# Attention in half steps, with layer 0's keys and values projected first

### What does this kernel compute?

```python
def attention(query, key, value, mask):            # query (4, 512, 256), 16 heads of 16
    q, k, v = query @ Wq.T + bq, key @ Wk.T + bk, value @ Wv.T + bv
    scores = jnp.einsum('bhqd,bhkd->bhqk', q, k) / sqrt(16)
    scores = jnp.where(mask == 0, -inf, scores)    # layer 0 only
    out = jnp.einsum('bhqk,bhkd->bhqd', softmax(scores), v)
    return out.transpose(0, 2, 1, 3).reshape(B, S, 256) @ Wo.T + bo
x = x + tanh(g_xattn[l]) * attention(layernorm(x), ctx, ctx, mask)
```

### What was edited?

A unit is cut into eight half steps instead of four steps. Each half step has one `G` pair, one `F` pair, then one k-tile of weighing (even ones) or a small block (odd ones). `Q` of later batches and `O` are split in halves (`Q0`, `O0` come first), and `O` uses the small work's bank. Layer 0's keys (`kc`) and values (`vc`) of all four batches are projected in the opening, partly among the 16 first pairs, into buffers that lie in `pt` and beyond it; batches 2 and 3 have their values stored to DRAM and loaded again. The first exponentials wait for these stores. The opening takes the statistics of batch 0 first and those of the others later. Some loads are reordered, layer 1's weights come during layer 0's first batch.

```diff
 BESIDE = {
-    (0, 0): [("nm", 0, 1)],
-    (0, 1): [("Q", 1, 0)],
-    (0, 2): [("K", 1, 0)],
+    (0, 1): [("nm", 0, 1)],
+    (0, 2): [("Ta", -1, 0)],
     (0, 3): [("on", -1, 3)],
-    (1, 0): [("nm", 0, 2)],
-    (1, 1): [("on", 0, 0), ("V", 1, 0)],
+    (0, 5): [("Q0", 1, 0)],
+    (0, 7): [("Q", 1, 0)],
+    (1, 1): [("nm", 0, 2)],
     (1, 2): [("Ta", -1, 1)],
-    (1, 3): [("K", 1, 1)],
...
-def step_pairs(b, u, k):
-
-    f = first_pairs(*ahead(b, u))[2 * k:2 * k + 2] if ahead(b, u) else [None, None]
-    return [x for pr in range(HP) for x in (("G", b, u, k, pr), f[pr]) if x]
+OPENING = [("kc", 0, 0), ("kc", 0, 1), ("Tx", 0, 0), ("vc", 0, 0), ("Tx", 0, 1), ("vc", 0, 1), ("Q", 0, 0), ("kc", 1, 0), ("Q", 0, 1),
+           ("kc", 1, 1), ("vc", 1, 0), ("vc", 1, 1)]
+AMONG = {1: ("kc", 2, 0), 3: ("kc", 2, 1), 5: ("vc", 2, 0), 7: ("vc", 2, 1), 9: ("nm", 0, 0), 10: ("kc", 3, 0), 11: ("Tx", 1, 0), 12: ("kc", 3, 1),
+         13: ("Tx", 1, 1), 14: ("vc", 3, 0), 15: ("vc", 3, 1)}
...
+def body(b, u, h):
+    return [second_pair(b, u, h)] + ([ahead(b, u, h)] if ahead(b, u, h) else []) + beside(b, u, h)
...
+        early = [arena[:, pt_at + i * KD * S:pt_at + (i + 1) * KD * S].rearrange("p (k n) -> p k n", k=KD) for i in range(3)]
+        c_bufs = [cT_b] + early
+        k_more = arena[:, pt_at + 3 * KD * S:pt_at + 5 * KD * S].rearrange("p (k c n) -> p k c n", k=KD, c=2)
...
                 for b in range(NB):
-                    for u, k in STEPS:
-                        for name in step_pairs(b, u, k):
-                            if name[0] == "G":
-                                second(name)
-                            else:
-                                first(name)
-                        if k == 2:
-                            weigh(b, u, 0)
-                            weigh(b, u, 1)
-                        elif k == 0 and (b or u):
-                            before = (b, u - 1) if u else (b - 1, NU - 1)
-                            weigh(*before, 2)
-                            weigh(*before, 3)
-                        then(beside(L, b, u, k))
...
+                    for u, h in STEPS:
+                        second(second_pair(b, u, h))
+                        if ahead(b, u, h):
+                            first(ahead(b, u, h))
+                        if h == 0 and (b or u):
+                            weigh(*((b, u - 1) if u else (b - 1, NU - 1)), TB - 1)
+                        elif h and h % 2 == 0:
+                            weigh(b, u, h // 2 - 1)
+                        for name in beside(b, u, h):
+                            step(name)
...
+                    for m in range(KD):
+                        for i in range(2):
+                            act.wait_ge(s(f"k0_put{m}{i}"), 32 * NB // 2)
+                    act.wait_ge(s("v0_put"), 16 * 2)
```

### What does the profiler show before the change?

One profiled execution on the slowest core, in us unless ns is written; L12 is line 12 of the kernel. 1 busy time (PEld: TensorE's weight loads), 2 busy tenths in 40 slices (PEclk: granted clock), 3 DMA queues, 4 the chain that ended last, 5 costly groups with the idle time before them and its releaser, 6 DMA issues.

```text
span 1068.8 us, 12376 instructions
## 1 busy us (share of the span) xinstructions
PE 819.6 (77%) x4434; PEld 462.2 (43%) x4438; DVE 661.7 (62%) x1032; ACT 512.4 (48%) x724; POOL 165.9 (16%) x124
## 2 busy tenths in 40 slices
PE   4588889888886726899999975278888888892646
PEld 2233333333433715688888853133333333341214
DVE  6467666656753277855555357286677676736687
ACT  2045554545574213366666521125565565671853
POOL 6220020000000029711110056320020000000000
PEclk9569899889999557899999998658899898997877
DMA  7623342332301713044440059543341342100002
GB/s 257 163 66 110 91 120 61 101 100 64 87 2 71 243 34 107 21 146 143 154 155 33 20 199 349 173 111 112 79 129 42 80 129 61 31 2 0 0 1 79
DMA packets 56293, 104.86 MB, mean 98 GB/s; under 512 B 7593, under 2 KB 29993, under 8 KB 55218
## 3 DMA queue, kind: packets, MB, share of 16 engines
q1 hardware_dynamic: 47586, 90.82, 28.1%
q0 software_dynamic: 3072, 8.39, 2.4%
q10 hardware_dynamic: 5584, 4.98, 1.4%
HBM read 65.89 MB, written 37.76 MB: 97 GB/s over the span
## 4 chain that ended last, share of the span: by engine, by line
PE 56%; DVE 16%; ACT 14%; issue 7%; DMA 3%; POOL 2%; SPq 0%; ACTq 0%; DVEq 0%; POOLq 0%
PE ps L717 13%; ACT arena L979 9%; PE ps L825 8%; PE ps L814 7%; PE ps L692 5%; DVE arena L1185 5%; PE ps L642 5%; PE ps L703 4%; PE ps L680 3%; POOL arena L571 2%; PE ps L652 2%; PE ps L784 1%; PE ps L633 1%; DVE k_stack L1376 1%; DMA x_res<-x 1%
## 5 line engine op out<-in xcount | busy, mean ns | idle before, releaser
L1185 DVE TENSOR_REDUCE arena<-ps 128x2 f32<-128x1024 f32 x256 | 306.9, 1221 | 143.6 <-PE ps L692 143.4
L979 ACT ACTIVATE arena<-ps 128x1024 f32<-128x1024 f32 x256 | 248.3, 1022 | 70.1 <-PE ps L703 69.2
L692 PE MATMUL ps<-k_stack,q_stack 49*128 49x512 f32 x512 | 130.2, 509 | 80.4 <-ACT arena L979 56.0
L717 PE MATMUL ps<-arena 128*32 128x512 f32 x1024 | 144.4, 687 | 1.7 <-ACT arena L979 1.7
L703 PE MATMUL ps<-q_stack,k_stack 51*128 51x512 f32 x512 | 122.1, 481 | 9.6 <-DVE arena L1185 4.5
L825 PE MATMUL ps<-q_stack,k_stack 128*128 128x256 f32 x768 | 106.3, 290 | 17.1 <-DVE k_stack L1376 14.3
L692 PEld LDWEIGHTS ps<-k_stack,q_stack 49*128 49x128 f32 x512 | 54.1, 208 | 140.0 <-ACT arena L979 97.1
L825 PEld LDWEIGHTS ps<-q_stack,k_stack 128*128 128x128 f32 x768 | 102.4, 196 | 26.9 <-DVE k_stack L1376 16.7
L814 PE MATMUL ps<-k_stack,q_stack 128*128 128x512 f32 x384 | 103.9, 408 | 2.4 <-DVE k_stack L1357 2.4
L1376 DVE TENSOR_TENSOR k_stack<-arena,k_stack 128x512 fp32r<-128x512 f32 x64 | 50.9, 795 | 80.3 <-ACT k_stack L1032 80.3
L703 PEld LDWEIGHTS ps<-q_stack,k_stack 51*128 51x128 f32 x512 | 49.7, 192 | 80.6 <-issue 34.1
(11 more groups left out here) (194 smaller groups left out, 984.1 us busy)
## 6 DMA issues: line engine op xcount, KB each, us to landing
arena<-L_ffn_W SPq DMA_DIRECT2D x16, 1024.0 KB, 7.2
q_stack<-q_parts SPq DMA_DIRECT2D x64, 192.0 KB
k_stack<-k_parts SPq DMA_DIRECT2D x64, 192.0 KB
k_parts<-arena SPq DMA_DIRECT2D x16, 512.0 KB, 3.5
q_parts<-arena SPq DMA_DIRECT2D x16, 512.0 KB, 2.8
arena<-ctxT SPq DMA_DIRECT2D x8, 512.0 KB, 7.2
k_parts<-arena SPq DMA_DIRECT2D x16, 256.0 KB, 4.6
q_parts<-arena SPq DMA_DIRECT2D x16, 256.0 KB, 2.9
```

The lines of the kernel that those rows point to most:

```text
L692: ins = nc.tensor.matmul(ps[:, bank(L, name) + i, :], qs[rows, u, pr, qt * P:(qt + 1) * P], ks[rows, u, pr, :], start=True, stop=True)
L717: ins = nc.tensor.matmul(ps[GW * j:GW * (j + 1), PV, :], v_augs[b % 2][:, k, HU * u + j, :], pt[:, k, j, :], start=k == 0, stop=k == TB - 1)
L979: nc.scalar.activation(pt[:, k, pr:HU:HP, :], ps[:, bank(L, name):bank(L, name) + 2, :], ACT.Exp, scale=DH ** -0.5).then_inc(s("a_pair"), 1)
L1185: v.tensor_reduce(nmax[:, pr:HU:HP, qt], ps[:, bank(L, name):bank(L, name) + 2, :], axis=AX.X, op=ALU.max, negate=True).then_inc(s("d_pair ...
```

### How long did it take before?

| what | us |
|---|---|
| median of three runs | 1066.32 |
| the profiled execution's own time, and its span | 1070.5, 1068.8 |
| busy: TensorE, VectorE, ScalarE, GpSimd | 819.6, 661.7, 512.4, 165.9 |
| start of the first pass in layer 0 | 41.0 |
| layer 0, stretch 240 to 260: TensorE, VectorE, ScalarE busy | 17.33, 13.71, 11.85 |
| layer 1, stretch 780 to 800: TensorE, VectorE, ScalarE busy | 17.05, 15.00, 12.38 |
| last long piece of layer 1's output projection in the chain, start | 967.75 |

### Did it help?

Faster: a run takes 4.0% less time than it did.

The changed kernel takes 1024.18 us (median of four runs, 1019.11 to 1026.73) against 1066.15 us of the kernel before beside it; the ratio is 0.9601, with a 95% interval of 0.9561 to 0.9642. The profiled execution took 1026.73 us, its span is 1025.0 us.

The account below looks back on a forecast made before the run. The prediction took TensorE to set the pace in both attention bodies, often stopped waiting for exponentials. From 1066 us it took 44 for half steps and 23 for keys and values, added 7 for opening and output bank: 1006 us, range 980 to 1036.

Parts of the forecast that it names:

- Half steps, 22 us in each body: Both layers' attention bodies: one pair of each pass, then one short block, removes most waiting for exponentials; 22 us saved each.
- Keys and values out of layer 0's body, 23 us: Layer 0's attention body loses its key and value projections, 11.9 and 11.4 us of TensorE: 23 us saved.
- The opening, "about 5 us more": Opening before layer 0's first exponential: earlier start against added evictions and waiting for stores, about 5 us more in all.
- a start 8 us earlier: Opening: first pass starts earlier than at 41.0 us, as only the first batch's statistics stand ahead; 8 us gained.
- 6 us for more evictions: Opening: eight more VectorE evictions of some 0.7 us lie between the reductions, costing 6 us.
- 7 us for the stores: End of opening: first exponential waits until the last keys and values in its output buffer are stored, costing 7 us.
- The single bank of the output projection, 2 us: Ends of the layers: the output projection has only a single bank, costing 2 us.
- The strongest way to the other side: Bank waits every half step keep the bodies' pace, stores delay layer 0 over 23 us: 1075 us; slower given 0.07.

### Why the prediction came out 18 us too low

The prediction was 1006 us; 1024.18 were measured. The main cause of the gain was forecast, and one term of the sum, the opening, was mis-sized by 25 us. The total is off by less than that, in part by luck: the stretch between the two layers' attention bodies, for which the sum had no term, became 5.6 us shorter, and the bodies gave 69 us where 65 were counted.

- **Half steps, 22 us in each body: right.** The forecast was that the fourth pair of a step of four waits for the first exponential because only three pairs of banks turn, and that two pairs followed by one short block would lose that wait. Layer 1's body, whose only other changes are the halved projections and the output projection's bank, went from 254.4 to 232.7 us, 21.7 less. The wait of first-pass pairs for the exponentials fell there from 26.6 to 3.2 us; weighing's wait for them rose from 0.9 to 3.2. This is the main cause of the faster kernel: with the half steps joined again and all else as changed, the kernel took 1113.49 us, and with the projections joined as well 1100.71 us, with 31.1 us of that wait in layer 1, whose body took 266.5 us. That these two runs came out slower than the kernel before, also in layer 1, is explained only in part.
- **Keys and values out of layer 0's body, 23 us: right, by difference.** Layer 0's body lost 47.4 us, 25.7 more than layer 1's. The two kernels with whole steps, compared with the kernel before, show nearly the same surplus of layer 0, 20.9 and 20.6 us. That it is the projections was not run by itself.
- **The opening, "about 5 us more": wrong.** It is the step that failed: the first exponential came 30.0 us later. Its parts were a start 8 us earlier, 6 us for more evictions, and 7 us for the stores. The start was not earlier, with the first reduction at 43.25 us against 41.84: the small operations on batch 0's statistics and its normalising now come early, beside GpSimd's fills of constant rows (four of 3.5 us), and are held by them, so batch 0 was normalised at 21.5 us. With the fills held back until VectorE had normalised batch 0, that was done at 11.06 us, the first reduction came 7.4 us earlier and the kernel took 1015.84 us. In the kernel before only the statistics themselves, `BATCH_NORM_STATS2`, of this work ran beside the same fills, four in 1.41 us, and the small operations came behind the fills, so its trace showed no conflict. The Trainium skill's page "SBUF — State Buffer", in the section "Who interferes with whom", says that VectorE's two-port modes and GpSimd share one pair of ports as an exclusive lock for a whole instruction, that `tensor_scalar` can enter such a mode, and that `tensor_tensor` with both inputs in SBUF meets only those GpSimd operations that read. The trace agrees: a `TENSOR_SCALAR` on 4 columns took 1.95 us beside a fill and 0.17 without it, while a `TENSOR_TENSOR` on 4 columns took 0.16 us beside a fill.
- **The 6 us for evictions counted work, not turns.** The stretch from the first reduction to the first exponential grew from 20.9 to 49.6 us. The eight blocks of batches 2 and 3 share one bank, and VectorE emptied it only behind the next reduction, so TensorE and VectorE stood by turns, at a granted TensorE clock of 0.74 between 43 and 88 us. With only this order turned round, the stretch took 33.7 us, at a clock of 0.94 between 43 and 72 us, and the kernel 1006.84 us. With the fills held back and this order turned round, the kernel took 1002.19 us: these two causes hold 22 of the 25 us by which the term was too small.
- **The 7 us for the stores: about right.** In that last kernel 5.3 us pass from the end of the last eviction (65.27 us) to the first exponential (70.55), which waits for the last store; the last 1.28 us are the load of the exponential's table, which stands behind the same wait. In the changed kernel it was 5.3 us as well.
- **The single bank of the output projection, 2 us: more.** The last projection of each layer took 3.7 us before and 6.7 us here, between its first matmul and its last. In each, 0.94 us is the wait for the bank, and one block took 3.75 us, at 1.2 GHz, instead of 1.97. The bodies' gains above are net of this.

The strongest way to the other side was that waits in every half step keep the bodies' pace and that stores hold up layer 0 by more than 23 us. The waits did not come about, and of the 30 us that layer 0's exponentials came later the stores hold 5.3.

### What carries over to other kernels?

Where a few buffers turn between one producer and several consumers, send work in the smallest alternating units, and put the producer's own long blocks between them one at a time: here the consumers then had work during the blocks, and their waits and the producer's shrank. When work is moved into a stretch that looks idle, don't add up busy times: list for each moved piece which buffer it needs, who frees it, and what that engine does just ahead of it, as evictions that stood one reduction too late cost 17 us here. And see what runs on the neighbouring engine at that time: here a `TENSOR_SCALAR` of 0.17 us put beside a long fill ended when the fill ended.

### What did the runs show of the hardware?

A fill by GpSimd held small operations of VectorE for much longer than they last: 0.17 us became 1.95 and 2.69, and 0.41 became 3.45. It depends on the operation. Beside the same fills, `BATCH_NORM_STATS2` kept its time (four in 1.41 us, and in 1.38 with no fill beside them), and so did `TENSOR_TENSOR` on 4 columns (0.16 us); beside GpSimd's addition of a bias (2.34 us), a `TENSOR_SCALAR` of 0.18 us took 2.21.

The granted clock of TensorE went with the holes in its work: in the opening it was 0.74 with 12.5 us of waits ahead of the blocks and 0.94 with 3.3 us, and a block of values took 3.75 us at 1.2 GHz and 1.97 at 2.4. The kernel before ran its first pass, from 41 to 62 us, at 0.50 throughout.
